# Identity products in five idle gaps of TensorE, in the first and last steps of a 32-step pipeline

## The chip, the cores and the metric

The kernel runs on one core of a Trainium2 chip. The metric is the device time of one execution in microseconds (us); lower is better. TensorE's clock has two levels here, 1.2 and 2.4 GHz, and the profile shows which was granted: 0.50 or 1.00 of full speed.

## The reference

The input x is 8 sequences of 1024 tokens of 256 channels, in fp32. Three blocks follow one another, each after a layer norm:

```python
x = x + 0.5 * ffn(layernorm(x))
x = x + attn(layernorm(x))
x = x + 0.5 * ffn(layernorm(x))
```

The ffn mixes each token with the one before it, by the weights mu_k and mu_r, into xk and xr, and gives sigmoid(xr W_r^T) * (relu(xk W_k^T)^2 W_v^T). The attention is linear and causal: q, k and v are products of its input, k and v go through the compressor Wc We, the features are elu + 1, 16 query heads share 4 key heads of 16 channels, running sums over the tokens take the place of the scores of all pairs, the output goes through Wo, and a layer norm with gamma and beta follows the residual sum.

## The kernel before

A step is 128 tokens of two sequences, so there are 32 steps (k = 0 to 31). Each goes through the first ffn (`f1`), the attention and the second ffn (`f2`). The steps overlap: while `f1` works on one, attention works on earlier ones and `f2` on one five steps back. Every engine has a written order of stages. `fill` lists the stages of the first steps one by one, `body` is the loop of the middle steps, `drain` lists the last ones. Semaphores join the engines; a stage waits for its inputs, and by `left` for the readers of the PSUM bank that it is about to overwrite.

On TensorE the stages that matter here are these. `ffn_T` (through `transposes`, L407) transposes the normalised tile `f_h` into `bank_T`. ScalarE scales it into `f_w` (L792), and VectorE mixes `f_xk` and `f_xr` from the two (L1096). `ffn_K`, `ffn_R` and `ffn_V` (through `products`, L338) multiply by the weights into `bank_K`, `bank_R` and `bank_V`. ScalarE makes relu and its square (L806, L812) and tanh (L819), VectorE the gate (L1108), GpSimd the sum with x. `attn_T` transposes attention's input `h`, also into `bank_T`; `kv_product` (L338 into `bank_B`) and `q_product` (L479) follow. A product call of fp32 shows as two MATMUL records in the trace, a transpose as one.

Before the first stages TensorE waits for the identity matrix `ident` (semaphore `consts`, L299) and for the weights and the mu vectors of the ffn (`ffn_loaded`, L300), and transposes those weights (L304). In `fill`, step 0 also has attention's own preparation: `attention_weight_transposes` before the first `ffn_K` (L313, L315), `compressor_product` before the first `ffn_V` (L320), `kv_weight_products` before the first `kv_product` (L328, L331), and VectorE copies between them. GpSimd's queue in `fill` has the factors of step 0, the masks of attention (at their end a wait for all remaining weights, `w_loaded`, L1451), and then the factors of step 1, for which the normalisation of step 1 waits.

The start of `fill` on TensorE and the end of `drain`:

```python
ffn_T(0, 0, f1, psT1, nothing, 0)
ffn_K(0, 0, f1, nothing, 0)
ffn_T(1, 1, f1, psT1, mixed_f1, -1)
ffn_R(0, 0, f1, nothing, 0)
ffn_V(0, 0, f1, nothing, 0)
ffn_K(1, 1, f1, relu_f1, -1)
ffn_R(1, 1, f1, tanh_f1, -1)
ffn_V(1, 1, f1, gate_f1, -1)
attn_T(0, 0, mixed_f1, 1)
...
ffn_K(30, 0, f2, relu_f2, -1)
ffn_R(30, 0, f2, tanh_f2, -1)
ffn_T(31, 1, f2, psT2, mixed_f2, -1)
ffn_V(30, 0, f2, gate_f2, -1)
ffn_K(31, 1, f2, relu_f2, -1)
```

Of the kernel before, what the change touches and what calls it, by code (L numbers as in the profile page):

```python
# [9 lines left out]
P = 128  # L10
# [4 lines left out]
def macaron_program(nc, x, Wq, bq, Wk, bk, Wv, bv, Wc, We, Wo, bo, gamma, beta, W_r, W_k, W_v, mu_r, mu_k, out):  # L15
# [31 lines left out]
    with ctx:  # L47
        def sb(name, *shape):
            return ctx.enter_context(nc.sbuf_tensor(name, list(shape), F32))
# [23 lines left out]
        ident = sb("ident", P, P)  # L73
# [13 lines left out]
        def ffn_buffers(n):  # L87
            f = Ffn()
            f.stats, f.mv = sb(f"{n}_stats", P, 2, 6), sb(f"{n}_mv", P, 2, 2)
            f.veps, f.rstd = sb(f"{n}_veps", P, 2), sb(f"{n}_rstd", P, 2)  # L90
            f.negm, f.nmr = sb(f"{n}_negm", P, 2), sb(f"{n}_nmr", P, 2)
            f.h = sb(f"{n}_h", P, 2, D)
            f.w = sb(f"{n}_w", P, 2, CI, 2, P + 1)
            f.carry = sb(f"{n}_carry", P, NT + 1, 2 * CI * 2)
            f.xk, f.xr = sb(f"{n}_xk", P, 2, CI, 2, P), sb(f"{n}_xr", P, 2, CI, 2, P)
            f.relu, f.ka = sb(f"{n}_relu", P, CI, 2, P), sb(f"{n}_ka", P, 2, CI, 2, P)
            f.mixed = {"xk": f.xk, "xr": f.xr}
            f.th, f.t1 = sb(f"{n}_th", P, 2, D), sb(f"{n}_t1", P, 2, D)
            f.s = {s: sem(f"{n}_{s}_done") for s in
                   ("stats", "mv", "veps", "rstd", "nmr", "h", "hTp", "w", "carry", "xk", "xr",  # L100
                    "kp", "relu", "ka", "rp", "th", "vp",
                    "t1", "y")}
            return f

        f1, f2 = ffn_buffers("f1"), ffn_buffers("f2")
# [31 lines left out]
        def psum(name, banks=1):  # L137
            return ctx.enter_context(nc.psum_tensor(name, [P, banks * 512], F32))

        bank_T, bank_K, bank_R, bank_V = (psum(n) for n in ("bank_T", "bank_K", "bank_R", "bank_V"))  # L140
# [66 lines left out]
        LAST = STEPS - 1  # L207
# [17 lines left out]
        def upto(k):  # L225

            return min(k, LAST) + 1 if isinstance(k, int) else k + 1
# [67 lines left out]
        def _(pe):  # L295
            mm, tr = nc.tensor.matmul, nc.tensor.transpose


            pe.wait_ge(consts, 1)  # L299
            pe.wait_ge(ffn_loaded, FFN_ALL)  # L300
            for raw, bank in ((wk_raw, bank_K), (wr_raw, bank_R), (wv_raw, bank_V)):
                for ci in range(CI):
# [5 lines left out]
            def attention_weight_transposes():  # L308

                pe.wait_ge(kv_loaded, KV_ALL)  # L310
                for n, raw in enumerate((kraw, vraw)):
                    for ci in range(CI):
                        last = tr(bank_B0[0:KV, (n * CI + ci) * P:(n * CI + ci + 1) * P], raw[:, ci, :], ident[:])  # L313
                last.then_inc(setup_pe, 1)
                tr(bank_B1[0:KV, 0:KV], wc_sb[:], ident[0:KV, 0:KV]).then_inc(setup_pe, 1)  # L315
# [19 lines left out]
            def products(out_of, lhs_of, rhs_of):  # L335

                for ci in range(CI):
                    last = mm(out_of, lhs_of(ci), rhs_of(ci), start=ci == 0, stop=ci == CI - 1)  # L338
                return last
# [64 lines left out]
            def transposes(ps, src, done):  # L404
                for p in range(2):
                    for ci in range(CI):
                        last = tr(ps[:, ci, p, :], src[:, p, ci * P:(ci + 1) * P], ident[:])  # L407
                last.then_inc(done, 1)

            def ffn_T(k, q, f, ps, left, d):
                pe.wait_ge(f.s["h"], upto(k))
                left(k + d)
                transposes(ps, f.h, f.s["hTp"])

            def ffn_K(k, q, f, left, d):

                if f is f1 and isinstance(k, int) and k == 0:
                    attention_weight_transposes()  # L420
                pe.wait_ge(f.s["xk"], upto(k))
                left(k + d)
                if f is f1 and isinstance(k, int) and k == 0:
                    pe.wait_ge(w_ready, 1)
                for co in range(CI):
                    last = products(psK[:, co, :], lambda ci: wkT[:, ci, co * P:(co + 1) * P],
                                    lambda ci: f.xk[:, q, ci].rearrange("q p t -> q (p t)"))
                last.then_inc(f.s["kp"], 1)
# [21 lines left out]
                last.then_inc(f.s["vp"], 1)  # L450

            def attn_T(k, q, left, d):
                pe.wait_ge(A["h"], upto(k))
                left(k + d)
                transposes(psTA, h2, A["hTp"])

            def kv_product(k, q, left, d):
# [103 lines left out]

            def fill():
# [9 lines that stand above are left out]
                ffn_T(2, 0, f1, psT1, h2T_out, -2)  # L572
                kv_product(0, 0, nothing, 0)
                q_product(0, 0, nothing, 0)
                ffn_K(2, 0, f1, relu_f1, -1)
                attn_T(1, 1, mixed_f1, 1)
                k_transpose(0, 0, nothing, 0)
                ffn_R(2, 0, f1, tanh_f1, -1)
# [14 lines left out]
                scores(1, 1)  # L593
                ffn_K(3, 1, f1, relu_f1, -1)
                attn_T(2, 0, mixed_f1, 1)
                ffn_R(3, 1, f1, tanh_f1, -1)
                kv_product(2, 0, W_out, -2)
# [1038 lines left out]
```

## Time and profile before

| what | value |
|---|---|
| median of 3 runs | 708.96 us (706.1 to 709.59) |
| the profiled execution, its own time | 709.57 us |
| its span, first to last instruction | 707.8 us |
| TensorE (matmuls) busy | 675.1 us, 95% of the span |
| mean granted clock of TensorE | 0.986 |

The span leaves out 1.77 us of the profiled execution that lie around its instructions. That execution took 0.61 us more than the median. The granted clock is a mean over the whole span; the page also gives it for each fortieth of it.

### The profile page before, as it was taken

The numbers are of one execution on the slowest core, as the hardware profiler recorded it, in microseconds if no ns is written. First come the engines' busy times: TensorE is split into PE (matmuls) and PEld (weight loads), VectorE is DVE, ScalarE is ACT, GpSimd is POOL, SyncE is SP. The second block draws the span as 40 slices with busy tenths as digits, with TensorE's granted clock in tenths as the row PEclk, the third lists the DMA queues.
The fourth block names the chain that finished last, engine by engine and source line by source line (L and its number), as shares of the span: only waits on it lengthen the run. The fifth ranks groups of instructions, "written<-read, shape, count | busy, mean of one in ns | idle before, by whom it ended". The sixth has DMA issues, their size and how long they took to land.

```text
span 707.8 us, 28567 instructions
## 1 busy us (share of the span) xinstructions
PE 675.1 (95%) x11071; PEld 575.0 (81%) x11071; DVE 500.4 (71%) x1455; ACT 436.5 (62%) x1121; POOL 373.0 (53%) x705
## 2 busy tenths in 40 slices
PE   3798999999999999999999999999999999999886
PEld 3676888888888888888888888888888888887664
DVE  4347777777777777787777777777777787766772
ACT  2554666666666666766667676666666766665523
POOL 5433346654555665545556555555665545563532
PEclk9879999999999999999999999999999999999998
DMA  6100001110111110011111101111110011111101
GB/s 171 55 10 12 9 10 40 29 35 23 33 37 37 37 37 19 23 35 35 37 37 37 25 19 35 33 37 37 37 37 21 21 36 34 22 24 25 29 25 34
DMA packets 64665, 23.56 MB, mean 33 GB/s; under 512 B 46576, under 2 KB 64624, under 8 KB 64624
## 3 DMA queue, kind: packets, MB, share of 16 engines
q1 hardware_dynamic: 63760, 22.83, 13.1%
q8 instruction: 28, 0.46, 0.3%
q10 hardware_dynamic: 864, 0.16, 0.1%
q14 instruction: 13, 0.11, 0.1%
HBM read 12.36 MB, written 10.62 MB: 32 GB/s over the span
## 4 chain that ended last, share of the span: by engine, by line
PE 92%; DVE 2%; issue 2%; SPq 2%; ACT 1%; POOL 1%; DMA 0%; POOLq 0%; DVEq 0%; ACTq 0%
PE bank_V L338 16%; PE bank_R L338 16%; PE bank_K L338 15%; PE bank_B L338 12%; PE bank_A L479 9%; PE bank_T L407 6%; PE bank_B L518 5%; PE bank_A L512 5%; PE bank_B L544 3%; PE bank_A L496 2%; PE bank_B L407 2%; SPq L242 1%; PE bank_B L486 0%; SPq L239 0%; PE bank_A L328 0%
## 5 line engine op out<-in xcount | busy, mean ns | idle before, releaser
L338 PE MATMUL bank_K<-f_xk,wkT 128*128 128x256 f32 x512 | 123.5, 385 | 5.7 <-DVE f_xk L1096 5.4
L338 PE MATMUL bank_V<-wvT,f_ka 128*128 128x256 f32 x512 | 124.7, 387 | 0.0
L338 PE MATMUL bank_R<-wrT,f_xr 128*128 128x256 f32 x512 | 122.4, 383 | 0.3 <-DVE f_xr L1096 0.3
L338 PEld LDWEIGHTS bank_V<-wvT,f_ka 128*128 128x128 f32 x512 | 92.8, 191 | 22.3 <-issue 12.0
L338 PEld LDWEIGHTS bank_K<-f_xk,wkT 128*128 128x128 f32 x512 | 93.1, 192 | 18.4 <-DVE f_xk L1096 7.1
L1096 DVE SCALAR_TENSOR_TENSOR f_xk<-bank_T,muk,f_w 128x256 f32<-128x256 f32 x128 | 56.0, 479 | 70.4 <-ACT f_w L792 70.3
L338 PEld LDWEIGHTS bank_R<-wrT,f_xr 128*128 128x128 f32 x512 | 93.4, 192 | 13.4 <-DVE f_xr L1096 1.0
L789 ACT ACTIVATE f_w<-f_carry 128x8 f32 (+1 forms) x64 | 13.8, 215 | 99.9 <-PE bank_T L407 99.8
L1456 POOL TENSOR_TENSOR y_veps<-y_mv,eps_ln 128x2 f32<-128x2 f32 x32 | 6.4, 200 | 130.8 <-DVE y_mv L1064 130.7
L1486 POOL TENSOR_TENSOR x<-x_in,f_t 128x512 f32<-128x512 f32 x32 | 40.6, 1269 | 59.9 <-DVE f_t L1108 59.9
L479 PE MATMUL bank_A<-h2T,wkvq 128*32 128x128 f32 x2048 | 64.6, 279 | 0.6 <-issue 0.6
L338 PE MATMUL bank_B<-wo_p,attnT 128*128 128x256 f32 x256 | 61.0, 381 | 1.7 <-ACT attnT L845 1.7
L479 PEld LDWEIGHTS bank_A<-h2T,wkvq 128*32 128x32 f32 x2048 | 55.5, 112 | 5.4 <-issue 1.6
L1096 DVE SCALAR_TENSOR_TENSOR f_xr<-bank_T,mur,f_w 128x256 f32<-128x256 f32 x128 | 55.5, 476 | 2.9 <-ACT f_w L792 2.9
L338 PEld LDWEIGHTS bank_B<-wo_p,attnT 128*128 128x128 f32 x256 | 48.3, 190 | 9.3 <-ACT attnT L845 2.4
L1108 DVE SCALAR_TENSOR_TENSOR f_t<-f_th,bank_V 128x512 f32<-128x512 f32 x64 | 42.9, 670 | 17.1 <-issue 10.7
L1458 POOL TENSOR_TENSOR f_rstd<-f_veps,neg_half 128x2 f32<-128x2 f32 x64 | 51.4, 803 | 5.0
L792 ACT ACTIVATE f_w<-bank_T,omur 128x256 f32<-128x256 f32 x128 | 53.6, 478 | 0.0
L792 ACT ACTIVATE f_w<-bank_T,omuk 128x256 f32<-128x256 f32 x128 | 52.6, 462 | 0.0
L763 ACT ACTIVATE f_h<-x_in,f_nmr,f_rstd 128x256 f32 (+1 forms) x64 | 34.9, 593 | 27.1 <-POOL f_nmr L1467 27.1
L802 ACT ACTIVATE h2T<-bank_T 128x512 f32<-128x512 f32 x32 | 19.1, 597 | 51.7 <-PE bank_T L407 51.7
L806 ACT ACTIVATE f_relu<-bank_K 128x512 f32<-128x512 f32 x64 | 38.0, 595 | 18.9 <-PE bank_K L338 18.7
(120 smaller groups left out, 1400.1 us busy)
## 6 DMA issues: line engine op xcount, KB each, us to landing
x_in<-in_L_attn_x_dram SPq DMA_DIRECT2D x32, 256.0 KB, 2.8
out_dram<-x SPq DMA_DIRECT2D x32, 256.0 KB, 2.2
v_scratch<-vaug SPq DMA_DIRECT2D x64, 34.0 KB
vbd<-v_scratch SPq DMA_DIRECT2D x128, 16.0 KB
wk_raw<-in_L_ffn_W_k_dram SPq DMA_DIRECT2D x1, 256.0 KB, 3.8
wr_raw<-in_L_ffn_W_r_dram SPq DMA_DIRECT2D x1, 256.0 KB, 4.3
wv_raw<-in_L_ffn_W_v_dram SPq DMA_DIRECT2D x1, 256.0 KB, 4.3
wq_raw<-in_L_attn_Wq_dram SPq DMA_DIRECT2D x1, 256.0 KB, 4.1
```

The costliest lines, as they stand in the source:

```text
L338: last = mm(out_of, lhs_of(ci), rhs_of(ci), start=ci == 0, stop=ci == CI - 1)
L407: last = tr(ps[:, ci, p, :], src[:, p, ci * P:(ci + 1) * P], ident[:])
L479: last = mm(psQ[o:o + C, g, :], wkvq[:, ci, w:w + C], h2T[:, ci, p, :], start=ci == 0, stop=ci == CI - 1, skip_group_check=True, tile_posi ...
L512: last = mm(psA[j * C:(j + 1) * C, p, n], kbd[p * KV:(p + 1) * KV, n, j, :], qf[p * KV:(p + 1) * KV, q, :, n * C:(n + 1) * C], start=True, ...
L518: return mm(psO[n * C:(n + 1) * C, p, g * J:(g + 1) * J].rearrange("q j d -> q (j d)"), am[:, p, n, g, :], vbd[:, q, p, n].rearrange("q j ...
L763: last = activation(dst[:, p, :], src[:, p, :], ACT.Identity, bias=nmr[:, p:p + 1], scale=rstd[:, p:p + 1])
L792: last = activation(f.w[:, i, ci, :, 1:], ps[:, ci], ACT.Identity, scale=omu[:, ci:ci + 1])
L806: activation(f.relu[:].rearrange("q c p t -> q (c p t)"), bank_K[:, :], ACT.Relu).then_inc(f.s["relu"], 1)
L1096: last = v.scalar_tensor_tensor(out=f.mixed[name][:, q, ci], in0=ps[:, ci], scalar=mu[:, ci:ci + 1], in1=f.w[:, i, ci, :, 0:P], op0=ALU.mu ...
L1108: v.scalar_tensor_tensor(out=f.t1[:], in0=f.th[:], scalar=1.0, in1=psV, op0=ALU.add, op1=ALU.mult).then_inc(f.s["t1"], 1)
L1458: g_.tensor_tensor(rstd[:], veps[:], neg_half[:], ALU.pow).then_inc(s[names[1]], 1)
L1486: g_.tensor_tensor(x1[:, q], x_in[:, k % NT], f1.t1[:], ALU.add).then_inc(f1.s["y"], 1)
```

## The change

Five blocks of products of the identity with itself are added on TensorE, 39 calls in all. Fourteen come between the wait for `ident` and the wait for the ffn's weights, into `bank_K`. Seven come before the transposes of step 1 of `f1`, six before the transposes of attention's step 0 (both into `bank_T`), and six each before `ffn_K` of `f2` in steps 30 and 31 (`LAST - 1` and `LAST`, into `bank_K`). Nobody reads the results; the stage after each block overwrites them. For this the wait for the bank's last readers (`left`) goes ahead of the wait for the stage's input in `ffn_T`, `ffn_K` and `attn_T`, for all steps, and the block stands between the two.

```diff
--- before.py
+++ after.py
@@ -295,8 +295,18 @@
         def _(pe):
             mm, tr = nc.tensor.matmul, nc.tensor.transpose
 
+            def idle_products(out, n):
+
+                for _ in range(n):
+                    mm(out, ident[:], ident[:], start=True, stop=True, skip_group_check=True)
+
+            def idle_at(k, steps, out, n):
+
+                if isinstance(k, int) and k in steps:
+                    idle_products(out, n)
 
             pe.wait_ge(consts, 1)
+            idle_products(bank_K[:, 0:P], 14)
             pe.wait_ge(ffn_loaded, FFN_ALL)
             for raw, bank in ((wk_raw, bank_K), (wr_raw, bank_R), (wv_raw, bank_V)):
                 for ci in range(CI):
@@ -410,16 +420,20 @@
 
 
             def ffn_T(k, q, f, ps, left, d):
+                left(k + d)
+                if f is f1:
+                    idle_at(k, (1,), bank_T[:, 0:P], 7)
                 pe.wait_ge(f.s["h"], upto(k))
-                left(k + d)
                 transposes(ps, f.h, f.s["hTp"])
 
             def ffn_K(k, q, f, left, d):
 
                 if f is f1 and isinstance(k, int) and k == 0:
                     attention_weight_transposes()
+                left(k + d)
+                if f is f2:
+                    idle_at(k, (LAST - 1, LAST), bank_K[:, 0:P], 6)
                 pe.wait_ge(f.s["xk"], upto(k))
-                left(k + d)
                 if f is f1 and isinstance(k, int) and k == 0:
                     pe.wait_ge(w_ready, 1)
                 for co in range(CI):
@@ -450,8 +464,9 @@
                 last.then_inc(f.s["vp"], 1)
 
             def attn_T(k, q, left, d):
+                left(k + d)
+                idle_at(k, (0,), bank_T[:, 0:P], 6)
                 pe.wait_ge(A["h"], upto(k))
-                left(k + d)
                 transposes(psTA, h2, A["hTp"])
 
             def kv_product(k, q, left, d):
```

## Rows read from the trace of the kernel before

**Rows 1.** The page: busy time of TensorE, and its granted clock in 40 slices.

```profile
PE 675.1 (95%) x11071; PEld 575.0 (81%) x11071; DVE 500.4 (71%) x1455; ACT 436.5 (62%) x1121; POOL 373.0 (53%) x705
...
PEclk9879999999999999999999999999999999999998
```

**Rows 2.** The page: the chain that ended last, by engine.

```profile
PE 92%; DVE 2%; issue 2%; SPq 2%; ACT 1%; POOL 1%; DMA 0%; POOLq 0%; DVEq 0%; ACTq 0%
```

**Rows 3.** Windows between the changes of the granted clock (column PEclk, after POOL).

```profile
19.70:23.00 3.30, 3.30 (x9) 2.12 (x8) 0.87 (x3) 1.49 (x5) 0.00 (x0) 0.50 0.28 100
...
33.40:43.40 10.00, 9.40 (x88) 8.10 (x88) 2.85 (x11) 4.16 (x12) 4.84 (x10) 0.50 0.01 2
...
688.80:692.00 3.20, 2.94 (x8) 1.87 (x7) 2.64 (x9) 0.59 (x1) 1.02 (x3) 0.50 0.23 82
```

**Rows 4.** Timeline of TensorE, first 60 us: start, us, line, idle before.

```profile
7.89 1.09 PE L304 MATMUL bank_K<-ident,wk_raw 128*128 128x128 f32 x4 [7.89 <-DMA mur<-in_L_ffn_mu_r_dram]
...
10.48 1.06 PE L407 MATMUL bank_T<-ident,f_h 128*128 128x128 f32 x4
...
14.21 1.99 PE L338 MATMUL bank_K<-f_xk,wkT 128*128 128x256 f32 x8 [1.57 <-DVE f_xk L1096]
18.33 0.66 PE L407 MATMUL bank_T<-ident,f_h 128*128 128x128 f32 x4 [2.13 <-ACT f_h L763]
18.83 2.83 PE L338 MATMUL bank_R<-wrT,f_xr 128*128 128x256 f32 x8
21.59 0.47 PE L320 MATMUL bank_A<-we_sb,wcT 64*64 64x64 f32 x2
...
24.85 2.00 PE L338 MATMUL bank_K<-f_xk,wkT 128*128 128x256 f32 x8 [0.36 <-DVE f_xk L1096]
...
32.12 0.66 PE L407 MATMUL bank_T<-ident,h 128*128 128x128 f32 x4 [1.81 <-ACT h L763]
33.55 1.08 PE L407 MATMUL bank_T<-ident,f_h 128*128 128x128 f32 x4 [0.78 <-ACT h2T L802]
34.56 1.97 PE L328 MATMUL bank_A<-wce,kvrawT 64*128 64x64 f32 x8
...
37.83 2.08 PE L338 MATMUL bank_B<-wkvq,h2T 128*128 128x128 f32 x8 [0.45 <-DVE bv_rep L1054]
39.84 3.64 PE L479 MATMUL bank_A<-h2T,wkvq 128*32 128x128 f32 x64
...
48.85 1.16 PE L338 MATMUL bank_B<-wkvq,h2T 128*128 128x128 f32 x8
49.84 0.60 PE L407 MATMUL bank_T<-ident,f_h 128*128 128x128 f32 x4
```

**Rows 5.** Timeline of all engines, first 40 us.

```profile
1.25 0.29 POOL L1423 TENSOR_SCALAR_AFFINE_SELECT ident<-ident 128x128 f32<-128x128 f32 x1 [0.24 <-POOL ident L1422]
...
13.27 0.88 DVE L1096 SCALAR_TENSOR_TENSOR f_xk<-bank_T,muk,f_w 128x256 f32<-128x256 f32 x2 [0.91 <-ACT f_w L792]
...
15.64 0.27 POOL L1464 TENSOR_TENSOR f_negm<-f_mv,neg_one 128x2 f32<-128x2 f32 x1 [2.04 <-DMA wo_p<-in_L_attn_Wo_dram]
...
17.19 1.09 ACT L763 ACTIVATE f_h<-x_in,f_nmr,f_rstd 128x256 f32<-128x256 f32 x2 [3.70 <-POOL f_nmr L1467]
...
22.09 0.21 DVE L1045 COPY wce<-bank_A 64x64 f32<-64x64 f32 x1 [5.83 <-PE bank_A L320]
```

**Rows 6.** Timeline of TensorE, the end.

```profile
641.41 1.96 PE L479 MATMUL bank_A<-h2T,wkvq 128*32 128x128 f32 x64
...
688.10 3.28 PE L338 MATMUL bank_K<-f_xk,wkT 128*128 128x256 f32 x8 [1.86 <-DVE f_xk L1096]
691.64 2.19 PE L338 MATMUL bank_R<-wrT,f_xr 128*128 128x256 f32 x8 [0.26 <-DVE f_xr L1096]
...
697.62 2.00 PE L338 MATMUL bank_K<-f_xk,wkT 128*128 128x256 f32 x8 [1.63 <-DVE f_xk L1096]
```

**Rows 7.** Timeline of VectorE, the end.

```profile
690.74 0.85 DVE L1096 SCALAR_TENSOR_TENSOR f_xr<-bank_T,mur,f_w 128x256 f32<-128x256 f32 x2
```


## The prediction

> **What bounds the kernel now.** I read the page first, for who is busy and what the chain of the end is made of. TensorE is busy for 95% of the span, and its granted clock is at 0.9 or more in all slices but the second, the third and the last [rows 1]; the chain that ended last runs through TensorE for 92% [rows 2]. So the kernel is bound by TensorE, and whatever the first steps save there is saved in the total: the middle has no slack that would swallow it. Next I cut the span at the places where the granted clock changes. In 19.7 to 23.0, 33.4 to 43.4 and 688.8 to 692.0 us it is 0.50, the level of 1.2 GHz, and TensorE works for nearly all of these 16.5 us [rows 3]. Third, the timeline of TensorE around them, for what it did before each fall. Ahead of the first it had waited 2.13 us for `f_h` of step 1; ahead of the second 1.81 us for attention's `h` and 0.78 us for the copy of `h2T` [rows 4]; ahead of the third 1.86 us for `f_xk` of step 30 [rows 6]. A gap of 1.57 us before 14.21 [rows 4] and one of 1.63 us before 697.62 [rows 6] were followed by no fall. These are the gaps that the blocks go to, with the wait at the start as the fifth. Last, the other engines' rows say who set the end of each gap [rows 5, 7].
>
> One caution about the clock column: it reads full from the first microsecond, yet four transposes take 1.06 to 1.09 us at 7.89 and 10.48, as much as the four at 33.55 in the low stretch (1.08), where those at 18.33 and 32.12 take 0.66 [rows 4]. So TensorE starts at the low level, and is at the high one by 14.21: the eight records there take 1.99 us, the eight at 688.10, low for most of their time, 3.28 [rows 4, 6].
>
> **The price of a block.** A call of the identity with itself is fp32, 128 columns: the form of `kv_product`, whose four calls (eight records) run from 48.85 to 49.84 at the high level, 0.25 us a call, and from 37.83 to 39.84 at the low one, 0.50 us [rows 4]. The 39 calls add 78 matmul records. At the high level seven take 1.75 us against a gap of 2.13, six take 1.5 us against 1.81, 1.86 and 1.63: each fits, so I cost them at nothing; the cover is the wait that stands there anyway. At the low level they take 3.5 and 3.0 us and don't fit. No wait is added. The two waits only change places, and what TensorE has queued behind them needs both; no DMA and no other queue is touched.
>
> **Block 1, at the start.** `ident` is ready at 1.54 us and the weights at 7.89 [rows 4, 5]. Fourteen calls at the low level take 7.0 us and would end at 8.6, 0.7 late; as the clock should rise on the way, they end between about 5.1 (all high) and 8.6, and I take 7.5, in time. Then the transposes from 7.89 to 10.48, 0.86 us for four, should go at the high level's pace. 0.66 for 1.06 to 1.09 is 0.4 less for each of four groups, so `f_h`'s transposes are done 1.6 us sooner, and `f_xk`, which VectorE began at 13.27 after `f_w` [rows 5], is too. ffn_K of step 0 then starts near 12.6 instead of 14.21. What is late next: step 1. Its `f_h` started at 17.19 behind GpSimd's factors, and GpSimd had waited for the DMAs of `wo_p` until 15.64 [rows 5]. No change on TensorE moves that. So the transposes of step 1 stay at 18.33, and block 1 is worth nothing in itself, between a loss of 0 and a gain of 0.
>
> It costs something indirectly. It widens the gap before 18.33 to some 3.7 us, and TensorE now waits some 1.7 us ahead of 12.6 after a shorter piece of work.
>
> The Trainium skill ("TensorE: Matmul & The Clock Gate", Part 4, on transposes) says that transposes don't count as TensorE activity for the clock. By that rule the transposes could not have raised it here and ffn_K of step 0 would be its first user at the low level without the block; the trace disagrees, 1.99 us at 14.21 after nothing but transposes. The sum is the same either way, since step 1 hangs on `wo_p`.
>
> **Block 2, before step 1's transposes.** It starts as soon as ffn_K of step 0 is done and `f_xr` is read, near 14.6, and ends near 16.4; the last 1.9 us before 18.33 stay empty, because a block stands at the front of its gap. If it runs at the low level for a while (which the gap before it makes possible), it reaches nearer to 18.33 and protects better. So I give it an even chance to keep 19.7 to 23.0 high. If it does: ffn_R from 18.83 to 21.59 takes 2.76 us at mostly the low level, against about 1.7 (eight records such as the 1.99 at 14.21 without their tail), 1.05 less; VectorE's copy at 22.09, which had waited 5.83 us for `compressor_product` (L320), comes as much sooner, and with it `f_xk` of step 1, for which ffn_K waits at 24.85 [rows 4, 5]. With L320's own share that is 1.1 us. Bounds: 0 and 1.1.
>
> **Block 3, before attention's step 0.** From 30.3 (32.12 less 1.81) it fills 1.5 us, leaving 0.3 and the later 0.78. If the clock then stays high from 33.4 to 43.4, by differences of rows: transposes 1.08 to 0.66, 0.42; L328 1.97 us, whose pace at the high level no row shows, between 0 and half, and as the other forms gain 40 to 50% I take 0.9; four more such records in L331, 0.42; `kv_product` 2.08 to 1.16, 0.92; `q_product` 3.64 to 1.96, 1.68 [rows 4, 6]. Together 4.3 us (3.0 without L328 and L331). ScalarE and VectorE pieces between them keep their lengths and are not in the sum. But this stretch has thin work: small products on 64 columns, then 0.45 us of wait for `bv_rep`, and once they run at double speed TensorE waits there longer. In the trace before the clock stayed low all through it, to the end of `q_product`. I therefore expect one fall of some 3.3 us, like the two short ones [rows 3], later and over `kv_product` and `q_product`. It gives back 1.65. Bounds of block 3: 0 and 4.3; value 2.65.
>
> **Blocks 4 and 5, at the end.** Block 4 takes ffn_K of step 30 from 3.28 to about 2.0 us, but ffn_R after it waits for `f_xr`, which VectorE writes from 690.74 to 691.59 behind other work [rows 7]; it starts at 691.64 as before [rows 6]. So 1.3 us of saving become a gap, and what is left is ffn_R's own excess, 2.19 against 1.99, 0.2 us. Block 5 stands before 697.62, where the clock did not fall: nothing, or up to 1.7 in an execution where it would have.
>
> **The sum.** 1.1 + 4.3 + 0.2 = 5.6 us if all holds. With the fall that I expect (1.65) and block 2 at half (0.55) it is 3.4: 709.57 to 706.2 for the profiled execution, 0.61 less against the median, 705.6. The low stretches need not lie the same in every execution: the three runs spread over 3.5 us, about what one long stretch is worth.
>
> **The rivals.**
> 1. *All gaps are bridged.* 709.57 - 5.6 - 0.61 gives 703.4. For it: the longest gap that was followed by no fall is 1.63 us, and after the change hardly a longer one is left but that before 18.33.
> 2. *The falls move, and remain.* A block at the front of its gap only shifts it, and the clock falls behind what is left of the waits around 33.5 and 37.8. Only 0.2 at the end, and some 0.5 to 1 of a shorter stretch, remain: 708.0. For it: the clock stayed low there with TensorE 94% busy [rows 3].
> 3. *The products don't bear on the clock*, or the gaps are not what takes it: 708.96 less 0.2, 708.8. Beside it stands the Trainium skill ("TensorE: Matmul & The Clock Gate", Why this matters for your kernels), which asks for gaps well longer than the ones here before the clock falls. By that rule the change buys nothing. The trace speaks against it: all three falls came behind gaps of 1.8 to 2.1 us.
> 4. *Slower: the blocks run at the low level.* At 0.50 a call they overrun: 3.5 - 2.13, 3.0 - 1.81, 3.0 - 1.86 and 3.0 - 1.63, 1.4 + 1.2 + 1.1 + 1.4 = 5.1, giving 714.1. It decides from 0.27 to 0.31 us a call, gap by calls. Against it: the clock was high when each of these gaps began.
>
> **Chances.** Forecast 0.40 (its own range 704.4 to 707.0), rival 1 0.18, rival 2 0.27, rival 3 0.08, rival 4 0.07. The range of 8 in 10 reaches from rival 1 to rival 2 with the shares of both beyond: 703.2 to 708.6. A measurement of this kernel tells about 0.5% (3.5 us) from no change. Faster than that, below 705.4: rival 1 and something over half of the forecast, 0.42. Within it: 0.51. Slower: 0.07.
>
> **What would show it.** Clock windows: full from the middle of block 1, full over 19.7 to 23.0 or not, and one low stretch of 3.3 us in 33 to 42 instead of 10. The four transposes at 7.89 in some 0.66 us. ffn_K of step 0 near 12.6, while the transposes of step 1 stay at 18.3. `q_product` of step 0 starting near 38 to 39 instead of 39.84. ffn_R of step 30 still waiting for `f_xr`, now over 1.6 us. The prediction is wrong if a block ends after its gap's releaser, if the low stretch after 33 is as long as before, or if none is left.

## The result

Over 17 runs each the median went from 708.96 us (706.1 to 710.67) to 704.24 us (702.54 to 707.33); the ratio is 0.9948, with a 95% interval of 0.9935 to 0.9961. That is 0.52% faster, and the interval lies clear of 1. Applied to 708.96 the ratio gives 705.3 us; the prediction said 705.6. The profiled execution of the changed kernel took 702.54 us with a span of 700.8 us; it is the shortest of its 17 runs. So every reading of that profile is one of a lucky execution.

The page, TensorE's busy time and the granted clock in 40 slices, where [rows 1] are those of before:

```profile
PE 678.0 (97%) x11149; PEld 580.1 (83%) x11149; DVE 500.2 (71%) x1455; ACT 436.6 (62%) x1121; POOL 372.8 (53%) x705
...
PEclk9999999999999999999999999999999999999999
```

TensorE is busy 2.9 us longer (the blocks run 12.2 us), in a span 7.0 us shorter, and the clock is at 0.9 or more in every slice. The windows around the changes of the granted clock, against [rows 3]:

```profile
1.60:7.10 5.50, 5.46 (x28) 5.27 (x28) 0.99 (x5) 1.69 (x2) 2.13 (x12) 1.00 0.90 242
12.80:16.20 3.40, 3.40 (x13) 2.84 (x12) 1.45 (x7) 0.00 (x0) 1.40 (x5) 0.50 0.44 112
16.30:698.80 682.50, 665.83 (x11088) 568.98 (x11086) 493.06 (x1430) 432.37 (x1112) 363.89 (x666) 1.00 0.13 30
```

Of the three low stretches of before none is left. There is a new one, from 12.8 to 16.2 us, and it lies over ffn_K of step 0 and block 2. Another begins at 698.9 us, when TensorE has long ended its last product (at 696.0), and costs nothing. The timeline of TensorE over the first 40 us, against [rows 4]; L301 are the blocks, and line numbers after it are larger by 10 to 15:

```profile
1.60 5.46 PE L301 MATMUL bank_K<-ident 128*128 128x128 f32 x28 [1.60 <-POOL ident L1438]
7.50 0.65 PE L314 MATMUL bank_K<-ident,wk_raw 128*128 128x128 f32 x4 [0.43 <-DMA mur<-in_L_ffn_mu_r_dram]
...
12.13 3.16 PE L348 MATMUL bank_K<-f_xk,wkT 128*128 128x256 f32 x8 [2.06 <-DVE f_xk L1111]
15.09 2.27 PE L301 MATMUL bank_T<-ident 128*128 128x128 f32 x14
18.29 0.66 PE L417 MATMUL bank_T<-ident,f_h 128*128 128x128 f32 x4 [0.94 <-ACT f_h L778]
18.79 1.89 PE L348 MATMUL bank_R<-wrT,f_xr 128*128 128x256 f32 x8
...
23.83 1.97 PE L348 MATMUL bank_K<-f_xk,wkT 128*128 128x256 f32 x8 [0.97 <-DVE f_xk L1111]
...
29.08 1.50 PE L301 MATMUL bank_T<-ident 128*128 128x128 f32 x12
31.00 0.66 PE L417 MATMUL bank_T<-ident,h 128*128 128x128 f32 x4 [0.42 <-ACT h L778]
32.35 0.66 PE L417 MATMUL bank_T<-ident,f_h 128*128 128x128 f32 x4 [0.69 <-ACT h2T L817]
32.94 1.10 PE L338 MATMUL bank_A<-wce,kvrawT 64*128 64x64 f32 x8
...
34.93 1.16 PE L348 MATMUL bank_B<-wkvq,h2T 128*128 128x128 f32 x8 [0.45 <-DVE bv_rep L1069]
36.02 1.95 PE L494 MATMUL bank_A<-h2T,wkvq 128*32 128x128 f32 x64
37.90 1.99 PE L348 MATMUL bank_K<-f_xk,wkT 128*128 128x256 f32 x8
```

and ffn_K of step 2 in the same view of the kernel before:

```profile
43.41 2.04 PE L338 MATMUL bank_K<-f_xk,wkT 128*128 128x256 f32 x8
```

Block 1 ends at 7.06 and the weights come at 7.50; four transposes now take 0.65 us instead of 1.09. ffn_K of step 0 starts 2.08 us earlier, but runs at the low level (3.16 us), and the transposes of step 1 are at 18.29, where they were at 18.33. Block 2 has a part at the low level and takes 2.27 us. From there on the clock holds: ffn_R takes 1.89 us instead of 2.83, ffn_K of step 1 comes 1.02 us earlier. Block 3 leaves 0.42 us of its gap. L328 takes 1.10 us for 1.97, `kv_product` 1.16 for 2.08, `q_product` 1.95 for 3.64, and ffn_K of step 2 starts at 37.90 instead of 43.41, 5.51 us earlier.

The end, against [rows 6] (timeline of TensorE):

```profile
679.11 1.50 PE L301 MATMUL bank_K<-ident 128*128 128x128 f32 x12
681.07 1.99 PE L348 MATMUL bank_K<-f_xk,wkT 128*128 128x256 f32 x8 [0.46 <-DVE f_xk L1111]
684.61 1.99 PE L348 MATMUL bank_R<-wrT,f_xr 128*128 128x256 f32 x8 [1.54 <-DVE f_xr L1111]
...
688.80 1.50 PE L301 MATMUL bank_K<-ident 128*128 128x128 f32 x12
690.60 1.99 PE L348 MATMUL bank_K<-f_xk,wkT 128*128 128x256 f32 x8 [0.29 <-DVE f_xk L1111]
```

ffn_K of step 30 takes 1.99 us and ffn_R behind it waits 1.54 us for `f_xr`. Step 30 is 7.03 us ahead at its ffn_K and step 31 7.02 us at its own: nothing was won in between.

**Not all of the 7.0 us is the change.** From 5.5 us ahead at ffn_K of step 2 the execution goes to 5.8 at the first ffn_K of `f2`, falls back to 2.3 by 117 us, is 3.9 ahead from 163 to 612 us (where both kernels need the same 6.06 and 14.35 us from one ffn_K to the next), and reaches 7.0 in the last steps. Those steps back and forth are pauses of TensorE which no other engine ends. Most stand in the middle of a run of small products, as in this piece of the timeline of the changed kernel:

```profile
90.69 0.66 PE L527 MATMUL bank_A<-qf,kbd 64*32 64x128 f32 x29
92.35 0.84 PE L527 MATMUL bank_A<-qf,kbd 64*32 64x128 f32 x35 [1.00 <-issue]
```

and in the kernel before, at another place, with 1.31 us:

```profile
160.12 0.64 PE L512 MATMUL bank_A<-qf,kbd 64*32 64x128 f32 x24 [1.31 <-issue]
```

Over the whole span the waits with the releaser "issue" sum to 5.7 us before and 4.5 us after, so about 1.2 us of the 7.0 are of this kind and say nothing of the clock. They are not the luck of one execution either. In after_again, a second profile of the changed kernel (below), they stand at the same instructions with nearly the same lengths: ahead of all 64, of the last 35 and of the last 6 products of a run, 1.28, 1.00 and 1.84 us in the one, 1.28, 0.92 and 1.85 in the other, 4.5 and 4.4 us in all. So they go with the program, and up to some 1.2 us of the gain in the timings may be theirs as well. No experiment here holds them fixed.

### The profile page after: what moved, and what is told of

The parts are those of the page before. It is cut to its first block, busy times and chain, and to the rows that moved or that the text cites. A ratio compares the mean times of both kernels' runs of the same rounds, so it can differ in the third digit from the quotient of the medians.

```text
span 700.8 us, 28720 instructions
## 1 busy us (share of the span) xinstructions
PE 678.0 (97%) x11149; PEld 580.1 (83%) x11149; DVE 500.2 (71%) x1455; ACT 436.6 (62%) x1121; POOL 372.8 (53%) x705
## 3 DMA queue, kind: packets, MB, share of 16 engines
q1 hardware_dynamic: 63760, 22.83, 13.4%
## 4 chain that ended last, share of the span: by engine, by line
PE 92%; issue 2%; SPq 2%; DVE 2%; ACT 1%; POOL 1%; DMA 0%; POOLq 0%; DVEq 0%; ACTq 0%
PE bank_V L348 16%; PE bank_R L348 16%; PE bank_K L348 16%; PE bank_B L348 12%; PE bank_A L494 9%; PE bank_T L417 6%; PE bank_B L533 5%; PE bank_A L527 5%; PE bank_B L559 3%; PE bank_A L511 2%; PE bank_B L417 2%; SPq L242 1%; PE bank_B L501 0%; SPq L239 0%; DMA wo_p<-in_L_attn_Wo_dram 0%
## 5 line engine op out<-in xcount | busy, mean ns | idle before, releaser
L494 PE MATMUL bank_A<-h2T,wkvq 128*32 128x128 f32 x2048 | 62.9, 274 | 0.4 <-issue 0.4
```

The source lines that it names most:

```text
L494: last = mm(psQ[o:o + C, g, :], wkvq[:, ci, w:w + C], h2T[:, ci, p, :], start=ci == 0, stop=ci == CI - 1, skip_group_check=True, tile_posi ...
```

## The experiments

All kernels were timed beside the kernel before, and their edits are shown against the changed kernel, shortened to the lines that matter (`pass` stands where a block was the only statement). "Low" below is the low time of an execution as its mean granted clock gives it, 2 x (1 - clock) x span, averaged over the runs. For the kernel before it was 11.1 us beside order_only, b1_only, b3_only and front_blocks, 13.0 beside b12, end_only, double23 and bridge_all, and 11.9 beside after_again, front_again, no_block1 and sized; beside the result it is not on record. The measure is rough. It counts the stretch after TensorE's last product (1.9 us of after's, 2.1 of before's, none in sized), and leaves out the low level at the start, where the column reads full.

| kernel | ratio | 95% interval | median, us | low, us |
|---|---|---|---|---|
| order_only | 1.0010 | 0.9995 to 1.0025 | 708.07 | 13.4 |
| b1_only | 1.0027 | 1.0010 to 1.0045 | 709.38 | 15.2 |
| b3_only | 0.9993 | 0.9974 to 1.0012 | 707.48 | 10.4 |
| b12 | 0.9991 | 0.9971 to 1.0012 | 706.98 | 13.1 |
| end_only | 0.9990 | 0.9970 to 1.0010 | 707.90 | 11.4 |
| front_blocks | 0.9982 | 0.9961 to 1.0003 | 706.59 | 12.2 |
| front_again | 0.9977 | 0.9954 to 1.0000 | 705.50 | 9.9 |
| no_block1 | 0.9970 | 0.9952 to 0.9988 | 705.57 | 3.8 |
| double23 | 0.9972 | 0.9952 to 0.9991 | 705.33 | 3.6 |
| bridge_all | 1.0000 | 0.9976 to 1.0025 | 708.48 | 6.7 |
| the change (result) | 0.9948 | 0.9935 to 0.9961 | 704.24 | 8.2 |
| after_again | 0.9938 | 0.9919 to 0.9957 | 703.74 | 4.7 |
| sized | 0.9927 | 0.9909 to 0.9945 | 703.06 | 2.6 |

### The order of the waits alone

```diff
-            idle_products(bank_K[:, 0:P], 14)
-                    idle_at(k, (1,), bank_T[:, 0:P], 7)
-                    idle_at(k, (LAST - 1, LAST), bank_K[:, 0:P], 6)
-                idle_at(k, (0,), bank_T[:, 0:P], 6)
```

> No product is added; only the two waits of ffn_T, ffn_K and attn_T change places. Every theory expects no difference, ratio 1.000 to within 0.002, and the low stretches of the kernel before. A gain of over 0.3% here would say that the order of the waits, and not the products, is what the change brings.

1.0010: no difference, as expected. Its profile had a surprise. Without any of the added products its low stretches lay at 14.2 to 17.6, 34.7 to 38.1 and 669.6 to 673.0 us, and ffn_K of step 2 began at 39.42, which is 3.99 of the 5.51 us that the changed kernel's profile is ahead. So one profile against another can't price the blocks: where the falls lie changes from execution to execution.

### Block 1 alone, and everything but block 1

```diff
 # b1_only
-                    idle_at(k, (1,), bank_T[:, 0:P], 7)
-                    idle_at(k, (LAST - 1, LAST), bank_K[:, 0:P], 6)
-                idle_at(k, (0,), bank_T[:, 0:P], 6)
 # no_block1
-            idle_products(bank_K[:, 0:P], 14)
```

> Only the fourteen products at the start. By the prediction they are worth nothing, since step 1 hangs on the DMAs of wo_p: the transposes of step 1 stay at 18.3 us, ratio 0.999 to 1.001. Theory of the start: TensorE at the high level earlier pulls the whole fill forward, by up to 1.6 us, ratio 0.998.

> The changed kernel without the fourteen products at the start. Alone they made it 0.27% slower, by the gap that they widen before step 1. If that holds beside the other blocks, this is 0.5 to 1.5 us faster than the full change. If the wider gap is what lets block 2 run at the low level and reach nearer to its end, as in the profile of the changed kernel, this is equal or up to 1 us slower.

Block 1 alone makes the kernel slower, by 0.27%, where nothing was expected. Against order_only, which has the same order of waits and was timed beside it, its mean is 1.3 us longer (709.73 against 708.40, 0.5 of uncertainty); against the kernel before it is 1.9. Timeline of TensorE, b1_only:

```profile
12.17 3.65 PE L348 MATMUL bank_K<-f_xk,wkT 128*128 128x256 f32 x8 [2.06 <-DVE f_xk L1110]
18.36 0.63 PE L417 MATMUL bank_T<-ident,f_h 128*128 128x128 f32 x4 [2.53 <-ACT f_h L777]
18.82 3.46 PE L348 MATMUL bank_R<-wrT,f_xr 128*128 128x256 f32 x8
...
25.49 1.97 PE L348 MATMUL bank_K<-f_xk,wkT 128*128 128x256 f32 x8 [0.96 <-DVE f_xk L1110]
```

The transposes of step 1 stay at 18.36, for they hang on the DMAs of `wo_p` and not on TensorE, so the 2 us won before them become a gap or go to the low clock. The clock is low over ffn_K of step 0 (3.65 us) and again over all of ffn_R (3.46 us), and ffn_K of step 1 comes at 25.49, 0.64 us later than before. Against this, no_block1 loses the other way: its mean is 2.1 us longer than that of after_again beside it (705.87 against 703.74, 0.6 of uncertainty), more than either forecast allowed. Its timeline:

```profile
14.07 2.57 PE L347 MATMUL bank_K<-f_xk,wkT 128*128 128x256 f32 x8 [1.73 <-DVE f_xk L1110]
16.43 2.84 PE L301 MATMUL bank_T<-ident 128*128 128x128 f32 x14
19.11 0.60 PE L416 MATMUL bank_T<-ident,f_h 128*128 128x128 f32 x4
...
24.58 1.97 PE L347 MATMUL bank_K<-f_xk,wkT 128*128 128x256 f32 x8 [0.96 <-DVE f_xk L1110]
```

and the granted clock there (windows, PEclk after POOL):

```profile
15.40:18.70 3.30, 3.30 (x15) 3.02 (x14) 0.82 (x5) 1.53 (x3) 1.33 (x4) 0.50 0.87 233
```

ffn_K of step 0 is late, block 2 starts at 16.43 at the low level, takes 2.84 us and ends past the gap: step 1 begins at 19.11 instead of 18.29 and ffn_K of step 1 at 24.58 instead of 23.83. Its mean clock is higher than the changed kernel's (3.8 us low against 8.2 and 4.7; what its first transposes lose at the start is not in that measure), and its time is longer all the same. But this profile is of an execution of 706.78 us. Of its 12, six had a clock of 0.999 or 1.000 and took 704.05 to 704.67 us, six had 0.993 to 0.998 and took 706.47 to 708.37. So block 1 earns its place beside block 2, and that it does so by making room for it is seen in one of the slower six alone.

### Blocks 1 and 2, and block 3 alone

```diff
 # b12
-                    idle_at(k, (LAST - 1, LAST), bank_K[:, 0:P], 6)
-                idle_at(k, (0,), bank_T[:, 0:P], 6)
 # b3_only
-            idle_products(bank_K[:, 0:P], 14)
-                    idle_at(k, (1,), bank_T[:, 0:P], 7)
-                    idle_at(k, (LAST - 1, LAST), bank_K[:, 0:P], 6)
```

> Blocks 1 and 2. In the profile of the changed kernel ffn_K of step 1 came 1.02 us earlier, which is what both together can give at most; in executions where the clock falls anyway they give nothing. Expected 0.3 to 1.0 us, ratio 0.9985 to 0.9995. If they also carry the clock over the later gap, it is over 2 us, ratio under 0.997.

> Only the six products before attention's step 0. If most of the gain is that of the stretch after them (4.3 us of the 5.5 us that the changed kernel has gained by ffn_K of step 2 in its profiled execution), this alone gives 2.5 to 4.3 us, ratio 0.994 to 0.9965. If the blocks need each other, because a low stretch from an earlier gap runs on or begins anew, it gives under 1.5 us.

Both ratios are below one and neither is clear of it. b12 lies where it was expected; block 3 by itself brings 0.5 us by the ratio, not 2.5 to 4.3. Both profiles are of long executions, b3_only's of the slowest of its 12 (711.89 us), b12's of the second slowest (710.23). In the profile of b3_only the clock was low from 35.7 to 42.5, over `kv_product` and `q_product`, and ffn_K of step 2 started at 42.73, with 0.68 of the 5.5 us. The same came in b12 (35.8 to 42.6) without block 3. Windows of b12, which also show a fall at the end:

```profile
687.80:694.40 6.60, 6.00 (x16) 4.28 (x15) 2.24 (x9) 2.55 (x5) 1.24 (x4) 0.50 0.12 42
...
35.90:42.50 6.60, 6.15 (x76) 5.26 (x75) 1.80 (x6) 3.13 (x8) 3.02 (x7) 0.50 0.00 0
```

### The front without the end, and the end alone

```diff
 # front_blocks and front_again
-                    idle_at(k, (LAST - 1, LAST), bank_K[:, 0:P], 6)
 # end_only
-            idle_products(bank_K[:, 0:P], 14)
-                    idle_at(k, (1,), bank_T[:, 0:P], 7)
-                idle_at(k, (0,), bank_T[:, 0:P], 6)
```

> Blocks 1 to 3 without the two at the end. The two at the end moved ffn_K of step 31 by nothing between the profiles (7.03 us ahead before them, 7.02 after), so by that the ratio equals that of the full change, 0.9948. If the end's blocks spare a low stretch in part of the executions, this is 0.3 to 1 us slower than the full change, ratio 0.9955 to 0.996.

> Only the two blocks at the end. The prediction gives them 0.2 us in the profiled execution and up to 1.7 us where the clock would have fallen behind the last gap: ratio 0.998 to 1.000.

> Blocks 1 to 3 once more, beside the full change. Theory: the end's blocks spare a low stretch over steps 30 and 31 in a part of the executions (it cost 1.9 us in one of the six profiles without them, 0.1 in another), so this is 0.2 to 0.6 us slower than the full change. Rival: the end's blocks are worth the 1.9 us that lay between the two means, and this is over 1.2 us slower.

> The changed kernel once more, unaltered, on the chip of the next three. If 0.9948 holds everywhere, it is 0.9935 to 0.996 here. If the three front blocks alone, which gave 0.9982 on another chip, are nearer to what the change brings, it is 0.996 to 0.998.

The change was measured again at 0.9938, so the result holds. Beside it, on the same chip, the front blocks alone gave 0.9977: the mean is 705.85 us against 703.74, 2.1 us apart (0.7 us of uncertainty from the spread of 11 and 6 runs). The ratio on another chip, 0.9982, says the same. So the two blocks at the end are worth more than the 0.2 to 0.6 us that I expected, though alone they give 0.7 us by the ratio (0.9990), not clear of nothing. front_blocks had been expected at 0.9948, or at 0.9955 to 0.996. What they can spare is seen in b12, which lacks them and whose clock fell at 687.7. Timeline of its TensorE at the end:

```profile
686.79 2.85 PE L348 MATMUL bank_K<-f_xk,wkT 128*128 128x256 f32 x8 [1.89 <-DVE f_xk L1110]
690.24 3.78 PE L348 MATMUL bank_R<-wrT,f_xr 128*128 128x256 f32 x8 [0.59 <-DVE f_xr L1110]
...
698.22 1.97 PE L348 MATMUL bank_K<-f_xk,wkT 128*128 128x256 f32 x8 [1.72 <-DVE f_xk L1110]
```

ffn_R takes 3.78 us instead of 1.99, and from ffn_K of step 30 to the end of the span it is 21.6 us against 19.7. But in the other six profiles of kernels without these blocks that stretch is 19.7 to 19.8 us. If one execution in seven loses 1.9 us, they bring 0.3 us. The rest, well over 1 us of the difference, no profile here shows. What the profiles do show is that the blocks keep the clock. Without them the gap before ffn_K of step 30 is 1.86 to 1.90 us in all seven, and the clock fell behind it in three (before, b3_only, b12) and not in four; in the seven profiles with them it fell in none. The fall itself is cheap, 1.9 us in b12 and 0.1 or less in the other two, where the time comes out of ffn_R's wait for `f_xr` (0.26 and 0.34 us instead of 1.48).

How lucky the profile of the result was is seen in after_again, the same program: it had one fall in block 3's stretch, where the result had none. Its windows and timeline:

```profile
20.00:34.70 14.70, 12.45 (x70) 10.14 (x68) 7.51 (x30) 7.90 (x18) 8.44 (x15) 1.00 0.06 19
34.80:38.20 3.40, 3.23 (x32) 2.92 (x36) 1.17 (x4) 2.00 (x6) 2.53 (x6) 0.50 0.00 0
```

```profile
12.52 1.99 PE L348 MATMUL bank_K<-f_xk,wkT 128*128 128x256 f32 x8 [2.06 <-DVE f_xk L1111]
14.35 1.72 PE L301 MATMUL bank_T<-ident 128*128 128x128 f32 x14
18.34 0.66 PE L417 MATMUL bank_T<-ident,f_h 128*128 128x128 f32 x4 [2.26 <-ACT f_h L778]
...
34.97 2.07 PE L348 MATMUL bank_B<-wkvq,h2T 128*128 128x128 f32 x8 [0.45 <-DVE bv_rep L1069]
36.97 2.53 PE L494 MATMUL bank_A<-h2T,wkvq 128*32 128x128 f32 x64
39.43 1.99 PE L348 MATMUL bank_K<-f_xk,wkT 128*128 128x256 f32 x8
```

`kv_product` takes 2.07 us and `q_product` 2.53, and ffn_K of step 2 starts at 39.43, 1.53 us behind the profile of the result. This is the single fall that the forecast counted with 1.65 us.

### More products than the gaps hold

```diff
 # double23
-                    idle_at(k, (1,), bank_T[:, 0:P], 7)
+                    idle_at(k, (1,), bank_T[:, 0:P], 14)
-                idle_at(k, (0,), bank_T[:, 0:P], 6)
+                idle_at(k, (0,), bank_T[:, 0:P], 12)
 # bridge_all
-                    idle_at(k, (1,), bank_T[:, 0:P], 7)
+                    idle_at(k, (1,), bank_T[:, 0:P], 14)
                     attention_weight_transposes()
+                    pe.wait_ge(w_ready, 1)
+                    idle_products(bank_K[:, 0:P], 7)
 # in ffn_R, with left(k + d) ahead of the wait for xr
+                if f is f2:
+                    idle_at(k, (LAST - 1,), bank_R[:, 0:P], 5)
```

> Blocks 2 and 3 doubled to 14 and 12 products, the rest as in the changed kernel. At 0.25 us a product block 2 ends 3.5 us after ffn_K of step 0, in time while that ends before 14.8, and block 3 takes 3.0 us in a gap of 1.9 and delays attention's transposes by 1.1 us: against the changed kernel +1.1 us, less what a block 2 that reaches nearer to the end of its gap spares. If a product costs more than its 0.25 us (its bank, its weights), the loss is over 2 us.

> The changed kernel with the gaps that it leaves or opens filled too: seven products after attention's weight transposes ahead of ffn_K of step 0 (a gap of 2.06 us in its profile), block 2 of 14 instead of 7, and five ahead of ffn_R of step 30 (1.54 us). If the executions still differ by where the clock falls, this takes most falls away: 1 to 2 us faster than the changed kernel and less spread, ratio 0.992 to 0.9935. If the falls come from the thin work after 33 us, it is no faster than the changed kernel.

Doubling block 2 and 3 takes the low time from 8.2 or 4.7 us to 3.6, and the kernel is no faster for it: 0.9972 against 0.9948 and 0.9938, some 2 us slower, where 1.1 less a saving was expected. Timeline of TensorE:

```profile
14.96 4.42 PE L301 MATMUL bank_T<-ident 128*128 128x128 f32 x28
19.22 0.60 PE L417 MATMUL bank_T<-ident,f_h 128*128 128x128 f32 x4
...
29.95 2.84 PE L301 MATMUL bank_T<-ident 128*128 128x128 f32 x24
32.62 0.60 PE L417 MATMUL bank_T<-ident,h 128*128 128x128 f32 x4
```

Block 2 runs for 4.42 us, part of it at the low level, and step 1 starts at 19.22; block 3 takes 2.84 us, as 12 times 0.24, and attention's transposes start right behind it at 32.62 instead of 31.00.

bridge_all is the clearest miss. No wait of over 1 us for another engine's tile is left in its profile behind the start, and its ratio is 1.0000 and its spread 7.2 us. Its executions split by the clock: those at 1.000 took 703.53 and 705.04 us, those at 0.991 took 710.33 and 710.50. The changed kernel's slope is smaller (0.996 to 0.998 in 702.5 to 704.8 us, 0.988 in 707.33). Its profile is one of the good executions, in which the 14 products take 3.29 us and end at 18.29 with nothing to spare:

```profile
11.07 1.83 PE L301 MATMUL bank_K<-ident 128*128 128x128 f32 x14
13.20 1.99 PE L348 MATMUL bank_K<-f_xk,wkT 128*128 128x256 f32 x8 [0.30 <-DVE f_xk L1115]
15.03 3.29 PE L301 MATMUL bank_T<-ident 128*128 128x128 f32 x28
18.29 0.66 PE L417 MATMUL bank_T<-ident,f_h 128*128 128x128 f32 x4
```

At the low level's 0.50 us a product the same block takes up to 7 us, 3.7 us past its gap. The low clock by itself explains the distance between the two groups: half of the low time at 0.991 is 0.009 x 709 = 6.4 us. It doesn't explain why the kernel is not faster than before. Its four executions at 0.993 to 0.995 took 708.5 to 708.9 us, the kernel before beside them at the same clock 705.0 to 708.4, 706.6 in the mean. That these 2 us are the overrun of block 2 is argued and not shown, since none of the slower executions was profiled.

### Sized to the gaps

```diff
-                    idle_at(k, (1,), bank_T[:, 0:P], 7)
+                    idle_at(k, (1,), bank_T[:, 0:P], 10)
-                    idle_at(k, (LAST - 1, LAST), bank_K[:, 0:P], 6)
+                    idle_at(k, (LAST - 1,), bank_K[:, 0:P], 7)
+                    idle_at(k, (LAST,), bank_K[:, 0:P], 6)
-                idle_at(k, (0,), bank_T[:, 0:P], 6)
+                idle_at(k, (0,), bank_T[:, 0:P], 7)
+                idle_products(bank_A1[:, 0:P], 2)
                 ffn_T(2, 0, f1, psT1, h2T_out, -2)
 # in ffn_R, with left(k + d) ahead of the wait for xr
+                if f is f2:
+                    idle_at(k, (LAST - 1,), bank_R[:, 0:P], 5)
```

> All gaps bridged without an overrun: block 2 of 10 products, block 3 of 7 plus two more into bank_A before the transposes of step 2, block 4 of 7, block 5 of 6, and five before ffn_R of step 30. Expected over a mean low stretch of some 4 us an execution, as with the doubled blocks (3.6), without their overrun of some 1 to 2 us: 1 to 1.5 us faster than the changed kernel, ratio 0.992 to 0.994. If the fall over kv_product comes from the work and not from the gaps, it is no faster.

0.9927, within the range expected and the fastest kernel of this study; its six runs lie in 701.8 to 703.55 us and its low time is 2.6 us. Windows:

```profile
1.60:700.00 698.40, 678.57 (x11173) 581.27 (x11173) 500.15 (x1455) 436.73 (x1121) 372.35 (x698) 1.00 0.14 34
```

Behind the start its clock was never below full in the profiled execution. It is 0.7 us faster than the change in the median beside it, where 1 to 1.5 was expected; the two intervals overlap, so the step from the change to this one is likely and not proven. The narrower spread (1.75 us against 4.79 in 17 runs, 2.14 in the 6 beside it) points the same way.

### What the fourteen profiles say together

One profile prices nothing here, but the fourteen (before, after and the twelve experiments) can be counted. The table has three places, and in how many profiles the clock was low there, with and without the block ahead of the place.

| place | with the block | without it |
|---|---|---|
| ffn_R of step 0, behind block 2 | low in 2 of 9 | low in 4 of 5 |
| block 3's stretch, about 33 to 43 us | low in 5 of 9, 3.0 us in the mean of all | low in 5 of 5, 7.5 us in the mean |
| steps 30 and 31, blocks 4 and 5 | low in 0 of 7 | low in 3 of 7 |

The kernels differ in other blocks and block sizes too, so this is a count and not a measurement; all three places point the same way.

Three of the low stretches lie far from every block of this change. They came behind the pauses of the program itself: in front_blocks at 121.2 us behind one of 2.12 us, in b3_only at 633.0 behind one of 1.93, and in order_only at 669.6 behind one of 1.00 and a wait of 0.82. Timeline of TensorE, front_blocks:

```profile
120.79 0.42 PE L527 MATMUL bank_A<-qf,kbd 64*32 64x128 f32 x6 [2.12 <-issue]
```

## Why the prediction was right or wrong

**The bound and the place of the gain: right.** TensorE sets the end, low stretches in the first steps are what was lost, and a gain there runs through to the end: both kernels take the same time a step from 163 to 612 us.

**The price of a block: right.** Twelve records took 1.50 us at the high level (block 3), 0.25 us a call, and at that level each block fitted. Block 1 ended at 7.06 us for the 7.5 taken.

**Block 3's stretch: right in size, wrong in how often.** If the clock holds it saves 4.3 us: between the transposes at 33.55 [rows 4] and ffn_K of step 2 it was 9.86 us, and is 5.55 (32.35 to 37.90), so 4.31. L328, which no row of before priced at the high level, saved 0.87 for the 0.9 taken. The step that failed is the single fall of some 3.3 us, as if it were the rule, set against the 10 us of one profile, as if they were the rule before; and with it the value of 2.65 for block 3. In the four profiles with blocks 1 to 3 unaltered the clock was low in this stretch for 0, 3.4, 6.8 and 6.8 us, 4.3 in the mean. In the five without block 3 it was 3.4, 6.8, 6.8, 10.2 and 10.2, 7.5 in the mean. Half of the difference, 1.6 us, is what these profiles would give block 3 (an estimate); alone it brought 0.5 us by the ratio. By the prediction's own words it was wrong "if none is left", and in the profile of the result none was left: there the place of the fall, over `kv_product` and `q_product`, was wrong, while after_again has it just so, though `q_product` began at 36.97 us and not at 38 to 39.

**Block 1 "worth nothing in itself": wrong.** The mechanism was right and was seen (step 1 hangs on `wo_p`, the gap widens), but I set its value at zero where it is 1.3 us of loss alone against order_only (1.9 against the kernel before), and a gain of some 2 us beside the other blocks (0.9970 without it, 0.9938 with it on the same chip). Of the loss, none is the pauses of the program, which sum to 6.6 us in both profiles; against the kernel before they are 0.9 us more. The prediction names the indirect cost and leaves it out of the sum; it also names that block 2 at the low level protects better, and doesn't see that this may need the room that block 1 makes.

**Block 2: right.** Even odds were fair: in the five profiles with blocks 1 and 2 as they stand in the change the clock held over ffn_R of step 0 in three (not in b12 and front_blocks). Where it held in the result, ffn_K of step 1 came 1.02 us earlier, for 1.1. That the block makes it hold is likely by the count above, not certain: order_only held there without it.

**Blocks 4 and 5: the mechanism right, the worth too small.** ffn_R did wait for `f_xr` (1.54 us), and the profile shows no gain between the steps. But the timings put the pair near 2 us in the company of the others, and only 0.3 of it is accounted for; where the rest comes from stays open.

**The sum was close by luck in part:** block 3 took too much of it, and blocks 1, 4 and 5 too little. It also started from a profile with more low time than most (19.8 us by its mean clock, against means of 11.1 to 13.0 for the kernel before), and it knew nothing of the 1.2 us of pauses that moved.

**Rivals.** All gaps bridged (703.4) describes the profiled execution (702.54) and sized (703.06). The falls that move and remain describe block 3 alone and b12. That the products have no bearing on the clock is ruled out by 11.9 us of low time before against 2.6 in sized, of which the end of the span explains 2 at most. The Trainium skill ("TensorE: Matmul & The Clock Gate", Why this matters for your kernels) would have only longer gaps than these matter; the traces disagree, since no gap between two pieces of work and ahead of a fall was over 2.53 us here. The slower side needed a block at the low level and an overrun; it is seen in the profiles of no_block1 and double23, and is likely in bridge_all. It took from them part or all of what the higher clock gave, and made none of them slower than before.

## What to carry to other kernels

Find who ends the gap before filling it: a block that makes TensorE ready sooner than its input only moves the idle time, here to a place where it cost 1.3 to 1.9 us. A block that fits only at the higher clock overruns where it starts at the lower one: 14 products took 3.29 us in one profile and 4.42 in another. A mean clock that rises is no proof of a faster kernel, as bridge_all and no_block1 show. And when what is changed works by chance (where the clock falls), judge by the spread of many executions: one kernel without any added product had seven tenths of the first steps' gain in its profile (3.99 of 5.51 us).

## What the hardware showed

The same kernel's low stretches lie elsewhere in each execution (12.8 to 16.2 us in after, 34.8 to 38.2 in after_again), and their lengths came out alike: 3.4, 6.8 or 10.2 us while TensorE worked (before: 3.4, 10.2, 3.4; after: 3.4; b3_only: 6.8, 6.8, 3.4, 3.4).

The same gap takes the clock in one execution and not in another. Ahead of step 1's transposes 2.26 us were left in after_again and 2.22 in front_blocks; the clock held over ffn_R behind the first (no low stretch before 34.8 us) and fell at 18.8 us behind the second.

The clock column reads full before the first fall, also while TensorE runs at the low level: block 1 of the changed kernel takes 5.46 us for 28 records, more than the 3.5 that the high level needs, with the column at 1.00 (the first of the windows shown of it).

The pauses in which TensorE waits for no other engine, up to 2.12 us long, come only in the first 175 us and in the last steps. The transfers of the instruction queue (q8) lie in the same parts: of 28, none between 175 and 600 us in the changed kernel. That the one waits for the other is likely and was not tested. They return at the same instructions in a second execution of the same program and move when instructions are added, so they add a microsecond or two to the difference between two programs.
